# A sequence layer with linear attention: the second phase of the kernel put in another order

**Profiler page.** One profiled execution on the slowest core, in us unless ns is written; L12 is line 12 of the kernel. 1 busy time (PEld: TensorE's weight loads), 2 busy tenths in 40 slices (PEclk: granted clock), 3 DMA queues, 4 the chain that ended last, 5 costly groups with the idle time before them and its releaser, 6 DMA issues.

```text
span 1029.4 us, 14323 instructions; the slowest of 8 cores (1021.7 to 1029.4 us)
## 1 busy us (share of the span) xinstructions
PE 930.1 (90%) x4672; PEld 445.0 (43%) x4672; DVE 638.7 (62%) x1018; ACT 347.5 (34%) x729; POOL 143.6 (14%) x142
## 2 busy tenths in 40 slices
PE   4699999999989997899999999999899899899695
PEld 1244444444435443344444444444445444344242
DVE  0366641666652359487388589578669668838734
ACT  0334433444442322234323423513514413342322
POOL 4000100000003313000000400400400310400100
PEclk9799999999999998899999999999999999999898
DMA  8979594896224202001601601501420230110202
GB/s 120 153 110 168 87 166 77 130 145 96 42 70 174 44 1 41 0 1 42 164 1 43 164 0 42 139 26 42 82 83 28 49 129 1 41 42 1 82 1 83
DMA packets 39881, 74.87 MB, mean 73 GB/s; under 512 B 3840, under 2 KB 20224, under 8 KB 39808
## 3 DMA queue, kind: packets, MB, share of 16 engines
q0 software_dynamic: 28368, 39.85, 25.9%
q1 hardware_dynamic: 11440, 34.09, 9.1%
HBM read 97.00 MB, written 16.78 MB: 111 GB/s over the span
## 4 chain that ended last, share of the span: by engine, by line
PE 62%; DVE 21%; issue 10%; ACT 4%; DMA 2%; POOL 1%; DVEq 1%; ACTq 0%; POOLq 0%
PE pd L376 11%; PE pd L524 10%; PE pd L495 10%; PE pd L348 9%; PE pd L454 7%; DVE xw L908 4%; DVE dd L879 4%; DVE th L903 3%; PE pd L542 3%; PE pd L555 3%; DVE xk L887 3%; PE pd L425 3%; PE pd L391 3%; DMA wk_sb<-wk 2%; DVE bs L912 2%
## 5 line engine op out<-in xcount | busy, mean ns | idle before, releaser
L524 PE MATMUL pd<-xk,wk_sb 128*128 128x512 bf16 x512 | 120.6, 398 | 25.5 <-DVE xk L887 12.9
L376 PE MATMUL pd<-xn,kn 128*128 128x512 bf16 x512 | 123.2, 385 | 4.0 <-ACT kn L626 4.0
L495 PE MATMUL pd<-m_sb,qT 128*128 128x512 bf16 x512 | 117.7, 391 | 5.7 <-DVE xw L844 5.7
L542 PE MATMUL pd<-wr_sb,xr 128*128 128x512 bf16 x512 | 122.1, 382 | 0.0
L555 PE MATMUL pd<-wv_sb,ka 128*128 128x512 bf16 x512 | 121.0, 379 | 0.0
L454 PE MATMUL pd<-wq_sb,xq 128*128 128x512 bf16 x512 | 116.1, 383 | 1.0 <-DVE xw L844 1.0
L348 PE MATMUL pd<-xt,wk_sb 128*128 128x512 bf16 x448 | 105.7, 379 | 0.0
L894 DVE TENSOR_TENSOR ka<-ka 128x512 bf16<-128x512 bf16 x64 | 47.0, 752 | 90.6 <-ACT ka L704 90.5
L714 ACT ACTIVATE th<-pd 128x512 f32<-128x512 f32 x64 | 38.2, 597 | 174.2 <-PE pd L542 174.2
L795 DVE SCALAR_TENSOR_TENSOR g_acc<-g_acc,al,pd 128x512 f32<-128x512 f32 x112 | 83.5, 747 | 14.8 <-PE pd L376 1.7
L524 PEld LDWEIGHTS pd<-xk,wk_sb 128*128 128x128 bf16 x512 | 51.1, 101 | 90.5 <-issue 37.8
(11 more groups left out here) (79 smaller groups left out, 1061.3 us busy)
## 6 DMA issues: line engine op xcount, KB each, us to landing
xw<-x SPq DMA_DIRECT2D x32, 512.0 KB, 5.9
out<-xw SPq DMA_DIRECT2D x32, 512.0 KB, 3.5
xn<-x POOLq DMA_DIRECT2D x8, 1024.0 KB, 10.9
xq<-xT POOLq DMA_DIRECT2D x8, 1024.0 KB, 13.4
xt<-xT POOLq DMA_DIRECT2D x7, 1024.0 KB, 18.7
wk_sb<-wk POOLq DMA_DIRECT2D x8, 256.0 KB, 17.6
wavT_sb<-wavT POOLq DMA_DIRECT2D x1, 2048.0 KB, 23.4
wo_sb<-wo POOLq DMA_DIRECT2D x1, 2048.0 KB, 35.3
```

Of the source, the lines that this page charges most:

```text
L376: m = e.matmul(bank(4 + 2 * (s % 2) + h), kn[s % 2][:, t * 128:(t + 1) * 128], xn[w % 2][:, t * D + 512 * h:t * D + 512 * (h + 1)], start= ...
L495: m = e.matmul(bank(2 + h), qT[:, d * T + 128 * t:d * T + 128 * (t + 1)], m_sb[:, d * D + 512 * h:d * D + 512 * (h + 1)], start=(d == 0), ...
L524: i = e.matmul(bank(m % 2), wk2[:, k * D + 128 * m:k * D + 128 * (m + 1)], xk[:, k * T:(k + 1) * T], start=(k == 0), stop=(k == 7))
L542: m = e.matmul(bank(4 + j % 2), xr[w % 2][:, k * T + 128 * t:k * T + 128 * (t + 1)], wr[:, k * D + 512 * h:k * D + 512 * (h + 1)], start=( ...
```

**Old kernel.**

| what | before |
|---|---|
| median of 3 runs | 1032.78 us (1032.39 to 1034.13) |
| the profiled execution's own time | 1031.04 us |
| its span in the profile (slowest core; cores 1021.7 to 1029.4) | 1029.4 us |
| PE busy, share of the span | 930.1 us, 90% |
| DVE busy | 638.7 us, 62% |
| ACT busy | 347.5 us, 34% |
| POOL busy | 143.6 us, 14% |
| granted PE clock of the slowest core, share of full speed | 0.963 |
| POOL `add_bo` operation (L289), mean of 32 | 2433 ns |
| `q_tile` (L454), 16 matmuls at full clock | 3.62 us |
| one `mix` operation (L887) in a stretch where POOL is idle | 0.74 us |
| a `kf_window` and a `u_tile` group of 64 matmuls | 13.8 us each |
| `kf_window` of the last window, 64 matmuls | 16.80 us |
| wait ahead of the last `q_transpose` of window 0 (L470) | 2.49 us |
| waits in the transition: L425 on ACT `gt`, L408 on ACT `gs` | 3.0 us, 1.7 us |
| DMA in the first 40 us: 16 engines busy from about 9 us on | 5.14 MB, 129 GB/s |
| first keys wait for their weights (chain of waits) | 24.42 us, until 34.03 us |

**Task.**

```python
q = softmax(x @ Wq, axis=-1)          # over the 1024 features of a row
k = softmax(x @ Wk, axis=-2)          # over the 4096 rows
ctx = (k.T @ (x @ Wv)) * 0.125
y = (q @ ctx) / 1024 @ Wo + bo
h = layernorm(x + y)
h_prev = h shifted by one row (row 0 is zero)
xr = mu_r * h + (1 - mu_r) * h_prev
xk = mu_k * h + (1 - mu_k) * h_prev
out = layernorm(h + sigmoid(xr @ Wr.T) * (square(relu(xk @ Wk.T)) @ Wv.T))
```

**Patch.** The following is changed.

- `z_tile` no longer takes the moments of z; a new `z_stats(w, t)` does, and DVE runs it after each `q_max(w + 2, t)` during `q_window(w + 2)`. DVE negates the mean (`nm2`), so that `rstd2` on POOL has two operations and not three.
- `out_apply` goes, one tile of 128 rows each, between the relus of the next window's `kf_relu`. Before, it ran two tiles after `r_tanh` 6 and two after `q_window`.
- `h_apply` runs ahead of the first `z_tile`.
- `add_bo(w + 2)` on POOL waits until `h_apply(w + 1)` is done and then runs; before, it came after `rstd2(w, 1)`.
- The attention (`u_tile`) of the last window runs inside `kf_window(6)`, and its `h_transpose`s start ahead of the first `c_tile` of window 6 (`h_from`). Its `mix` is spread before and between the `z_tile`s.
- `q_window(0)` runs ahead of the transposes and products of the context.
- The loads of mu_r, mu_k and bo wait for the first keys.

```diff
@@ -190,25 +194,25 @@
 
 
     def sync_program(e):
+        def load_x(w):
+            for t in range(NT):
+                e.dma_start(out=xw[w % 3][:, t * D:(t + 1) * D],
+                            in_=x_h[w * T + t * 128:w * T + (t + 1) * 128, :]
+                            ).then_inc(l_xw[w % 3], 16)
+
+        def store(w):
+            for t in range(NT):
+                e.wait_ge(oap, NT * w + t + 1)
+                e.dma_start(out=out_h[w * T + t * 128:w * T + (t + 1) * 128, :],
+                            in_=xw[w % 3][:, t * D:(t + 1) * D]).then_inc(sto[w % 3], 16)
+
+        e.wait_ge(kmm, 16)
         e.dma_start(out=mur[:], in_=mur_h.rearrange("(c p) -> p c", p=128),
                     allow_slow_non_contiguous=True).then_inc(lsm, 16)
         e.dma_start(out=muk[:], in_=muk_h.rearrange("(c p) -> p c", p=128),
                     allow_slow_non_contiguous=True).then_inc(lsm, 16)
         e.dma_start(out=bo_b[:], in_=bo_h.rearrange("(o d) -> o d", o=1).to_broadcast([128, D])
                     ).then_inc(lsm, 16)
-
-        def load_x(w):
-            for t in range(NT):
-                e.dma_start(out=xw[w % 3][:, t * D:(t + 1) * D],
-                            in_=x_h[w * T + t * 128:w * T + (t + 1) * 128, :]
-                            ).then_inc(l_xw[w % 3], 16)
-
-        def store(w):
-            for t in range(NT):
-                e.wait_ge(oap, NT * w + t + 1)
-                e.dma_start(out=out_h[w * T + t * 128:w * T + (t + 1) * 128, :],
-                            in_=xw[w % 3][:, t * D:(t + 1) * D]).then_inc(sto[w % 3], 16)
-
 
         e.wait_ge(gsa, 4)
         e.wait_ge(gsv, 4)
...
@@ -293,17 +297,13 @@
             e.tensor_tensor(rs1[:], ve1[:], mhalf[:], ALU.pow).then_inc(pw1, 1)
 
         def rstd2(w, half):
-            a, b = 2 * half, 2 * half + 2
+            r = slice(2 * half, 2 * half + 2)
             n = 2 * w + half + 1
-            mean = mv2[w % 2][:].rearrange("p (t s) -> p t s", s=2)[:, a:b, 0]
             e.wait_ge(vv2, n)
-            e.tensor_tensor(rs2[w % 2][:, a:b], ve2[w % 2][:, a:b], mhalf[:, a:b],
-                            ALU.pow).then_inc(gp2, 1)
+            e.tensor_tensor(rs2[w % 2][:, r], ve2[w % 2][:, r], mhalf[:, r], ALU.pow).then_inc(gp2, 1)
             e.wait_ge(gp2, n)
-            e.tensor_tensor(nmr2[w % 2][:, a:b], mean, rs2[w % 2][:, a:b], ALU.mult).then_inc(gq2, 1)
-            e.wait_ge(gq2, n)
-            e.tensor_scalar(nmr2[w % 2][:, a:b], nmr2[w % 2][:, a:b], -1.0, 0.0, ALU.mult,
-                            ALU.add).then_inc(pw2, 1)
+            e.tensor_tensor(nmr2[w % 2][:, r], nm2[w % 2][:, r], rs2[w % 2][:, r],
+                            ALU.mult).then_inc(pw2, 1)
 
         load_xq(0)
         e.wait_ge(lsm, 48)
...
@@ -315,14 +315,15 @@
         add_bo(2)
         rstd1(1)
         for w in range(NW):
-            if w >= 1 and w + 1 < NW:
+            if 1 <= w < NW - 1:
                 rstd1(w + 1)
+                if w + 2 < NW:
+                    e.wait_ge(hap, NT * (w + 2))
+                    add_bo(w + 2)
             rstd2(w, 0)
             if w + 3 < NW:
                 load_xq(w + 3)
             rstd2(w, 1)
-            if w >= 1 and w + 2 < NW:
-                add_bo(w + 2)
 
 
     def tensor_program(e):
...
@@ -526,6 +533,9 @@
                 i.then_inc(kfm, 1)
                 if m == 1 and q_left is not None:
                     q_transpose(q_left, 3)
+                    if q_left == NW - 1:
+                        for j in range(8):
+                            u_tile(q_left, j)
 
         def c_tile(w, j):
             t, h = j // 2, j % 2
@@ -572,13 +582,14 @@
                 k_transpose(s - 1)
             if s >= 10:
                 g_step(s - 2)
+        q_window(0)
         g_transpose(0)
         for c in range(8):
             if c < 7:
                 g_transpose(c + 1)
+            if c == 0:
+                q_transpose(0, 3)
             m_product(c)
-        q_window(0)
-        q_transpose(0, 3)
         for j in range(8):
             u_tile(0, j)
         q_window(1)
@@ -591,18 +602,16 @@
                 h_transpose(0, 4 + j)
         for w in range(NW):
             kf_window(w, w + 1 if 1 <= w < NW - 1 else None)
-            if 1 <= w < NW - 1:
+            if 1 <= w < NW - 2:
                 for j in range(8):
                     u_tile(w + 1, j)
-            c_tile(w, 0)
-            c_tile(w, 1)
-            if w + 1 < NW:
-                for c in range(4):
-                    h_transpose(w + 1, c)
-            for j in range(2, 8):
+            for j in range(8):
+                if w + 1 < NW and j == h_from(w):
+                    for c in range(4):
+                        h_transpose(w + 1, c)
                 c_tile(w, j)
-                if w + 1 < NW and j < 6:
-                    h_transpose(w + 1, j + 2)
+                if w + 1 < NW and 0 <= j - h_from(w) < 4:
+                    h_transpose(w + 1, 4 + j - h_from(w))
             if w + 2 < NW:
                 q_window(w + 2)
 
...
@@ -696,6 +705,12 @@
             e.activation(hr[c % 4][:, 1:T + 1], bank(c % 2), ACT.Copy, bias=0.0,
                          scale=1.0).then_inc(htv, 1)
 
+        def out_apply(w, t):
+            e.wait_ge(pw2, 2 * w + t // 2 + 1)
+            xs = xw[w % 3][:, t * D:(t + 1) * D]
+            e.activation(xs, xs, ACT.Identity, bias=nmr2[w % 2][:, t:t + 1],
+                         scale=rs2[w % 2][:, t:t + 1]).then_inc(oap, 1)
+
         def kf_relu(w, q_left):
             if w:
                 e.wait_ge(owm, 8 * w)
@@ -703,8 +718,10 @@
                 e.wait_ge(kfm, 8 * w + m + 1)
                 e.activation(ka[:, m * T:(m + 1) * T], bank(m % 2), ACT.Relu, bias=0.0,
                              scale=1.0).then_inc(kfr, 1)
-                if m == 2 and q_left is not None:
+                if q_left is not None and m == (1 if q_left == NW - 1 else 2):
                     q_evict(q_left, 3)
+                if m >= 3 and m < 7 and w:
+                    out_apply(w - 1, m - 3)
 
         def r_tanh(w, j):
             n = 8 * w + j
...
@@ -734,15 +744,23 @@
                 k_exp(s)
         e.wait_ge(siv, 1)
         e.wait_ge(kmm, NS)
-        for c in (0, 2, 4, 6):
-            g_scale(c)
+        g_scale(0)
+        g_scale(2)
+        g_scale(4)
+        q_exp(0, 0)
+        g_scale(6)
+        q_exp(0, 1)
+        q_evict(0, 0)
+        q_exp(0, 2)
+        q_evict(0, 1)
+        q_exp(0, 3)
+        q_evict(0, 2)
         gt_evict(0)
+        q_evict(0, 3)
         for c in range(8):
             if c in (1, 3, 5):
                 gt_evict(c + 1)
             m_evict(c)
-        q_window(0)
-        q_evict(0, 3)
         q_window(1)
         for c in range(4):
             h_evict(0, c)
@@ -751,20 +769,20 @@
             h_evict(0, c)
         for w in range(NW):
             kf_relu(w, w + 1 if 1 <= w < NW - 1 else None)
-            r_tanh(w, 0)
-            r_tanh(w, 1)
-            if w + 1 < NW:
-                for c in range(4):
-                    h_evict(w + 1, c)
-            for j in range(2, 8):
+            for j in range(8):
+                if w + 1 < NW and j == h_from(w):
+                    for c in range(4):
+                        h_evict(w + 1, c)
                 r_tanh(w, j)
-                if w + 1 < NW and j < 6:
-                    h_evict(w + 1, j + 2)
-                if j == 6:
+                if w + 1 < NW and 0 <= j - h_from(w) < 4:
+                    h_evict(w + 1, 4 + j - h_from(w))
+                if w == NW - 1 and j == 6:
                     out_apply(w, 0)
+                    out_apply(w, 1)
             if w + 2 < NW:
                 q_window(w + 2)
-            out_apply(w, 1)
+        out_apply(NW - 1, 2)
+        out_apply(NW - 1, 3)
 
 
     def vector_program(e):
...
@@ -887,8 +906,8 @@
             e.scalar_tensor_tensor(xk[:, c * T:(c + 1) * T], dd[c % 2][:], muk[:, c:c + 1], before,
                                    ALU.mult, ALU.add).then_inc(mixc, 1)
 
-        def kf_square(w):
-            for m in range(8):
+        def kf_square(w, ms):
+            for m in ms:
                 e.wait_ge(kfr, 8 * w + m + 1)
                 k = ka[:, m * T:(m + 1) * T]
                 e.tensor_tensor(k, k, k, ALU.mult).then_inc(kas, 1)
@@ -906,20 +925,24 @@
                 e.wait_ge(htm, 8 * (w + 1))
             e.wait_ge(zt, n + 1)
             e.scalar_tensor_tensor(xs, th[j % 4][:], 0.5, xs, ALU.mult, ALU.add).then_inc(zev, 1)
-            if j == 0 and w >= 1:
-                e.wait_ge(va2, NT * w)
-            e.wait_ge(zev, n + 1)
-            e.bn_stats(bs2[:, 6 * j:6 * (j + 1)], xs).then_inc(vb2, 1)
-            if h == 1:
-                if j == 1 and w >= 2:
-                    e.wait_ge(pw2, 2 * (w - 1))
-                e.wait_ge(vb2, n + 1)
-                e.bn_aggr(mv2[w % 2][:, 2 * t:2 * t + 2], bs2[:, 12 * t:12 * t + 12]).then_inc(va2, 1)
-            if j in (3, 7):
+
```

(117 more changed lines are left out.)

**After the run.** The kernel now needs 3.0% less time.

| | before | after |
|---|---|---|
| median | 1032.59 us (1031.97 to 1034.13, 4 runs) | 1001.36 us (1000.46 to 1002.58, 4 runs) |
| ratio to before | | 0.9696, 95% interval 0.9679 to 0.9713 |
| span in the profile, slowest core | 1029.4 us | 1001.0 us |
| granted PE clock of that core | 0.963 | 0.977 |

The kernel is 31 us faster. In some executions of some of these kernels the cores of a die show a lower granted clock, and all times, comparisons and windows here leave those out.

A forecast was written before the change was run, and what follows sets the result against it. PE was taken to bound the second phase, waiting about 5 us of an 81.7 us window. Terms 25 + 9 + 3 + 5 - 10 + 4 + 3 = 39 us less, about 2 left to new waits: 996 us, range 983 to 1013.

The forecast's parts named there:

- All gains together: Over the whole kernel, the expected gains of 25, 9, 3, 5, 4 and 3 us, before losses.
- The bias additions beside the mixing: Five POOL bursts beside mixing and gate tiles keep DVE some 6 us longer; most fits, 2 us each lost, 10 in all.
- The way to a slower kernel: Five bursts each cost PE 7 us plus 1.7 us of clock: 43 us lost, about 1036 us; slower, chance 0.03.
- The recurring waits: Second phase: PE waits for first normalization 14.6, relus behind output scaling 12.6, exponentials 7.7 us; some 25 of 35 back.
- The last mix: PE's single 9.2 us wait goes, the mix no longer behind all of window 6; slow clock after it, 3 us, too.
- The burst beside the last q window: Late second phase: POOL's bias additions slow a mix operation, PE waits, 16 matmuls take 5.28 not 3.62 us; gains about 5.
- The transition and the start: Transition returns 4 us of waits of 2.5, 3.0 and 1.7; small loads ahead of first keys return 3 of 3.9.
- The net: Whole kernel: terms sum to 39 us less, about 2 us of it left to new waits, giving 996 us.

**Why the prediction was right, and which terms were not.**

The prediction was 996 us with a range of 983 to 1013 us, and the time is 1001.4 us. The direction was right, and so were most of the mechanisms. Two large terms were mis-sized, in opposite directions, and it was luck that they nearly cancel. The cost of the bias additions was put at 10 us and is 32 us; with this alone put right the forecast would have been 1018 us. All gains together were put at 49 us and are about 64 us; with that alone put right it would have been 981 us. Neither lies in the range.

The main cause of the measured outcome: the order of the second phase without the new place of the bias additions takes 64 us off, and that new place gives 32 us back. Most of the 64 us come from PE no longer waiting for DVE and ACT. DVE's queue beside the gate tiles lost the moments of z (some 7 us per window), the normalization went ahead of the first gate tile, and the output scaling no longer stands ahead of relus. The part that the changed kernel can least do without is the moments' move: with the moments alone put back, it took 1041.65 us, slower than the 1032 us of the kernel before, and PE waited 43.4 us for exponentials that hang on DVE's late maxima. Of the 64 us, the scaling made alone gave 16.7 us, the special order of the second-last window about 7, the small loads 5 and the transition some 5. If the parts add up, some 30 us are left for the moments and the normalization together; this is an estimate, as neither was run alone.

- **The bias additions beside the mixing.** The prediction took 2 us for each of five bursts, 10 us in all, saying that most would fit into the room that the moments leave. This step failed. With the additions put back to where they were, and all else changed, the kernel took 968 to 969 us: the move costs 32 us, 6.5 us per burst. The move alone, made on the kernel before, cost 34 us. Four DVE operations took 2.1 to 2.8 us each rather than 0.7, a delay of 7.1 us, and there was no room for it: even without the moments DVE needs 3.53 us from one gate tile to the next, where PE needs 3.45 to 3.89 us, so DVE's first maximum of q, counted from the start of the attention, came 6.0 us later in a window with a burst than in one without. The way to a slower kernel that the prediction named, 43 us for the bursts and the clock behind them, was the right mechanism with three quarters of that size.
- **The recurring waits.** The prediction expected 25 of 35 us back from three waits of PE, for the first normalization, for relus behind the output scaling and for the exponentials. It was more. With the bursts out of the way a window took 75.76 us, where three windows of before took 80.9 to 83.1 us; that is 5 to 7 us per window and not 3.6 (25 us over seven). PE idle fell from about 5 to 1.2 us, and the granted clock stood at 1.00, where the three had 0.96 to 1.00. The scaling between relus alone gave 16.7 us, with a wait of 12.6 us to remove. The waits for the first normalization fell from 14.6 to 1.5 us. Two things were missed: nearly all of the idle time could go, and windows with so few waits kept the full clock.
- **The last mix.** The prediction took 9.2 us for PE's single wait for the last mix and 3 us for the slow clock after it. Both went: the last `kf_window` took 13.98 us after no wait, where it had been 16.80 us after 9.2 us. But the cause named, the order of the second-last window, accounts for 7 us only; with that order undone a wait of 4.1 us and 15.66 us of matmuls were left.
- **The burst beside the last q window.** The prediction took 5 us for bias additions that no longer run there. In that q window PE's waits for exponentials went from 4.2 to 1.6 us, and 16 matmuls from 5.28 to 3.62 us. That is 4.3 us, and with the bursts out of the way the 1.6 us were gone as well. The term was about right.
- **The transition and the start.** The prediction took 4 and 3 us. The first attention starts 5.6 us earlier, of which 2.6 us were there at the first transposes of the keys; it also no longer ran in part at the lower clock (13.97 us and not 15.66). So the transition gave about 4.7 us. Small loads put back at the start cost 5 us rather than 3.
- **The net.** Over the four windows from the third attention to the seventh the kernel lost 6.3 us; what it gained lies at the ends, 5.6 us by the first attention, 10.2 us from there to the third and 19.0 us behind the seventh. With the additions put back, these four windows took 303.0 us, where they take 326.4 us before and 332.7 us in the changed kernel. The new order gives 23 us there, and four of the five bursts take back 30 us.

The trace agrees with the Trainium skill, "SBUF — State Buffer", section "Who interferes with whom". It says that a DVE instruction with two SBUF inputs contends with a GpSimd instruction that reads SBUF, and that DVE with at most one SBUF input outside its two-port modes does not. Here the operations that stretched to 2.1 to 2.8 us (the residual xw<-th,xw, dd, xr) read two operands from SBUF, while the gate's th<-th,pd, which has one operand in PSUM, stayed at 0.68 us between them. The same section calls the shared port pair an exclusive lock, which agrees with stretched operations that take about as long as one addition does (10.64 us for four).

**What to carry to other kernels.**

Before a POOL (GpSimd) job with SBUF operands is moved, look at which DVE operations will run beside it: here most of those with two SBUF inputs took as long as one POOL instruction. Put it beside DVE work whose results are wanted late (here squares, which ended no later for it) or that reads PSUM, not beside the queue that paces PE; here that choice was worth 32 us, as much as the whole measured gain. When a change moves several things, measure the middle windows and the ends apart: a good total can hide that the steady state has not moved.

**What the runs showed of the hardware that was not expected.**

A DVE operation can wait for more than one addition of POOL. In both traces the first dd of window 0 took 6.98 and 7.00 us while a burst of four ran (9.26 us), and came through only at the burst's end, where in the later windows each operation that was held waited for about one.

The clash shows in both directions: half of POOL's additions in the kernel before took 2.33 to 2.35 us each, while most of those moved beside the mixing took 2.8 us.

PE's granted clock fell after some of PE's waits of about 2 to 9 us and not after others. The kernel before has the same wait for relus in two of its windows, with 48 matmuls behind it that once ran at full clock and once did not:

```profile
656.42 10.52 PE L524 MATMUL pd<-xk,wk_sb 128*128 128x512 bf16 x48 [2.14 <-ACT ka L704]
...
737.82 12.21 PE L524 MATMUL pd<-xk,wk_sb 128*128 128x512 bf16 x48 [2.13 <-ACT ka L704]
```

Behind a wait of 3.28 us, weight loads of the q tiles came every 0.43 us and not every 0.22 us, with a granted clock of 0.50, which is the 1.2 GHz level rather than 2.4 GHz, and 16 matmuls took 5.28 us and not 3.62 us. After the last wait for the mix of 9.2 us, 64 matmuls took 16.80 us; after one of 4.07 us, 15.66 us; with no wait, 13.98 us. In the windows with 1.2 us of waits in all it stayed at 1.00. That is the likely reason why removing a wait often gave more than the wait itself; no run sets the clock apart.
